# State scan laid out as (channel half, state) by (8 sequences, 128 channels), half of the sequences' state kept in PSUM

## The edit

The state becomes (channel half, state) on the partitions by (8 sequences, 128 channels). A decay's matmul streams 128 columns instead of 64, and a fill has four of them instead of eight. Sequences 0 to 3 ("near") keep their state in SBUF as before, with one multiplication and one addition of 512 columns a step. Sequences 4 to 7 ("far") keep theirs in PSUM: VectorE multiplies from one bank into another, TensorE accumulates the drive onto it, and ScalarE copies the sum to SBUF for the read-out. A drive matmul takes the two sequences of a group together, 36 rows deep, with zeros beside the blocks of `u_mov`. Stores and loads are cut by channel half, and the order of the stores, the next group's head, the softplus, the gate and the projection are laid out anew. Semaphores of the last mixture of experts are shared with the first.

```diff
-        STORES = 2 + 3 * TILES * PARTS
+        STORES = 2 + 2 * TILES * PARTS * 2
+        DT_STORES = TILES * PARTS * 2
...
-        decay = [at("decay", [P, PAIRS, CH // 2, DI, 2], skip=q * PAIRS * CH * DI * 4) for q in range(2)]
-        a_stat = at("a_stat", [P, DI // QD, P], BF16)
-        dt_mov = at("dt_mov", [P, PAIRS * CH, DI // QD], BF16)
-        u_mov = at("u_mov", [P, 2, 2 * SUB, DI], BF16)
+        decay = [at("decay", [P, NSEQ, CH // 2, P, 2], skip=q * NSEQ * CH * P * 4) for q in range(2)]
+        a_stat = at("a_stat", [P, QUAD, P], BF16)
+        dt_mov = at("dt_mov", [P, NSEQ * CH, QUAD], BF16)
+        u_mov = at("u_mov", [P, 2, 2, 2 * SUB, P], BF16)
...
+        near = at("h", [P, 2, SIDE, P])
+        far_sb = at("h", [P, 2, SIDE, P], skip=2 * SIDE * P * 4)
...
-                for dd in range(8):
-                    m = pe.matmul(bank[:, f % 2, dd * 64:(dd + 1) * 64], a_stat[rows, kb * 8 + dd, :], dt_mov[rows, :, kb * 8 + dd],
-                                  start=True, stop=True)
+                for dd in range(4):
+                    dq = kb * 4 + dd
+                    m = pe.matmul(bank[:, f % 2, dd * P:(dd + 1) * P], a_stat[rows, dq, :], dt_mov[rows, :, dq], start=True, stop=True)
                 m.then_inc(ss["arg"], 1)
 
-            def drive(s_):
+            def drive(s_, rg, to, fresh):
 
                 sc, tq = divmod(s_, SUB)
-                if tq == 0:
-                    pe.wait_ge(ss[f"u_in{sc % 2}"], 16 * 6 * (sc // 2 + 1))
+                rows = slice(64 * rg, 64 * rg + 2 * ROWS_K)
+                for pp in range(2):
+                    m = pe.matmul(bank[:, to, pp * DI:(pp + 1) * DI].rearrange("p (s d) -> p s d", s=2), b_stat[rows, sc % 2, pp * SUB + tq, :],
+                                  u_mov[rows, sc % 2, :, pp * SUB + tq, :], start=fresh and pp == 0, stop=True, skip_group_check=True)
+                return m
+
+            def drive_near(s_):
+                if s_ % SUB == 0:
+                    pe.wait_ge(ss[f"u_in{s_ // SUB % 2}"], 16 * 12 * (s_ // SUB // 2 + 1))
                 if s_ >= 2:
-                    pe.wait_ge(ss["h"], 2 * (s_ - 1))
-                for pair in (0, 2, 1, 3):
-                    pg, pp = divmod(pair, 2)
-                    rows = slice(64 * pg, 64 * pg + ROWS_K)
-                    m = pe.matmul(bank[:, 2 + pg + 2 * (s_ % 2), pp * DI:(pp + 1) * DI], b_stat[rows, sc % 2, pp * SUB + tq, :],
-                                  u_mov[rows, sc % 2, pp * SUB + tq, :], start=True, stop=True)
-                m.then_inc(ss["b"], 1)
-
-            def read_out(s_):
+                    pe.wait_ge(ss["h_near"], s_ - 1)
+                drive(s_, 0, 2 + s_ % 2, True).then_inc(ss["b_near"], 1)
+
+            def drive_far(s_):
+
+                if s_:
+                    pe.wait_ge(ss["ah_far"], s_)
+                drive(s_, 1, 4 + s_ % 2, s_ == 0).then_inc(ss["h_far"], 1)
+
+            def columns(s_, seq):
+                lo = 16 + QUAD * (s_ % SLOTS * NSEQ + seq) - 16 * (s_ // SLOTS % 2)
+                return c_flat[:, lo:lo + QUAD]
+
+            def read_out(s_, far_side):
 
                 c, tt = divmod(s_, CH)
-                pe.wait_ge(ss["h"], 2 * (s_ + 1))
-                if tt in (0, 8):
-                    pe.wait_ge(ss["cs"], 4 * c + 2 + 2 * (tt // 8))
-                if tt == 0 and c >= 2:
-                    pe.wait_ge(ss["t_norm"], c - 1)
-                for pair in range(PAIRS):
-                    lo = tt * P + pair * QUAD
-                    m = pe.matmul(bank[QUAD * pair:QUAD * (pair + 1), 6 + c % 2, 0:DI], c_flat[:, lo:lo + QUAD],
-                                  hstate[:, s_ % 2, pair, :], start=tt == 0, stop=tt == CH - 1, skip_group_check=True)
-                m.then_inc(ss["y"], 1)
+                if s_ % SUB == 0:
+                    pe.wait_ge(ss["cs"], 2 * (s_ // SUB + 1))
+                if far_side:
+                    pe.wait_ge(ss["h_copy"], s_ + 1)
+                else:
+                    pe.wait_ge(ss["h_near"], s_ + 1)
+                    if tt == 0 and c >= 2:
+                        pe.wait_ge(ss["t_norm"], c - 1)
+                state = far_sb if far_side else near
+                for n in range(SIDE):
+
+                    m = pe.matmul(bank[QUAD * n:QUAD * (n + 1), 6 + c % 2, far_side * P:(far_side + 1) * P], columns(s_, SIDE * far_side + n),
+                                  state[:, s_ % 2, n, :], start=tt == 0 and not far_side, stop=tt == CH - 1, skip_group_check=True)
+                m.then_inc(ss["y_far" if far_side else "y_near"], 1)
 
...
             for s_ in range(SEQ):
                 c, tt = divmod(s_, CH)
+                due = range(fills_by(tt - 1) if tt else 0, fills_by(tt)) if c + 1 < NCH else ()
                 if s_ + 1 < SEQ:
-                    drive(s_ + 1)
+                    drive_near(s_ + 1)
                 if s_:
-                    read_out(s_ - 1)
-                if c + 1 < NCH:
-                    for k in range(fills_by(tt - 1) if tt else 0, fills_by(tt)):
-                        fill((c + 1) * FILLS + k)
-                if c and tt == 4:
+                    read_out(s_ - 1, 0)
+                for k in due[:1]:
+                    fill((c + 1) * FILLS + k)
+                if s_ >= 2:
+                    read_out(s_ - 2, 1)
+                if s_:
+                    drive_far(s_)
+                for k in due[1:]:
+                    fill((c + 1) * FILLS + k)
+                if c and tt == 3:
                     turn(c - 1)
                 if c and tt == 6:
                     project(c - 1)
-            read_out(SEQ - 1)
+            read_out(SEQ - 1, 0)
+            read_out(SEQ - 2, 1)
+            read_out(SEQ - 1, 1)
...
+            def copy_far(s_):
+
+                act.wait_ge(ss["h_far"], s_ + 1)
+                if s_ + 1 < SEQ:
+
+                    act.wait_ge(ss["ah_far"], s_ + 1)
+                if s_ >= 2:
+                    act.wait_ge(ss["y_far"], s_ - 1)
+                act.activation(far_sb[:, s_ % 2, :, :], side(4 + s_ % 2), ACT.Copy).then_inc(ss["h_copy"], 1)
+
...
             def advance(s_):
 
                 c, tt = divmod(s_, CH)
+                of = decay[c % 2][:, :, tt // 2, :, tt % 2]
+                now, b = s_ % 2, (s_ + 1) % 2
                 if tt == 0:
                     dve.wait_ge(ss["decay"], FILLS * (c + 1))
                 if s_ >= 2:
-                    dve.wait_ge(ss["y"], s_ - 1)
-                for n in range(2):
-                    of = slice(2 * n, 2 * n + 2)
-                    if s_:
-                        dve.wait_ge(ss["h"], 2 * s_ - 1 + n)
-                    dve.tensor_tensor(hstate[:, s_ % 2, of, :], hstate[:, (s_ + 1) % 2, of, :], decay[c % 2][:, of, tt // 2, :, tt % 2], ALU.mult)\
-                       .then_inc(ss["ah"], 1)
-                dve.wait_ge(ss["b"], s_ + 1)
-                for n in range(2):
-                    of = slice(2 * n, 2 * n + 2)
-                    dve.wait_ge(ss["ah"], 2 * s_ + 1 + n)
-                    now = hstate[:, s_ % 2, of, :]
-                    dve.tensor_tensor(now, bank[:, 2 + n + 2 * (s_ % 2), :].rearrange("p (a d) -> p a d", d=DI), now, ALU.add)\
-                       .then_inc(ss["h"], 1)
+                    dve.wait_ge(ss["y_near"], s_ - 1)
+                if s_:
+                    dve.wait_ge(ss["h_near"], s_)
+                dve.tensor_tensor(near[:, now, :, :], near[:, b, :, :], of[:, 0:SIDE], ALU.mult).then_inc(ss["ah"], 1)
+                if s_:
+                    dve.wait_ge(ss["h_far"], s_)
+                    if s_ >= 2:
+                        dve.wait_ge(ss["h_copy"], s_ - 1)
+                    dve.tensor_tensor(side(4 + now), side(4 + b), of[:, SIDE:NSEQ], ALU.mult).then_inc(ss["ah_far"], 1)
+                dve.wait_ge(ss["b_near"], s_ + 1)
+                dve.wait_ge(ss["ah"], s_ + 1)
+                dve.tensor_tensor(near[:, now, :, :], side(2 + now), near[:, now, :, :], ALU.add).then_inc(ss["h_near"], 1)
...
-                sp.wait_ge(ss["b_round"], PARTS * (g + 1))
-                for j in range(PARTS):
-                    for b in range(PAIR):
-                        for ii in range(2):
-                            sp.dma_start(bp_scr[ii * 32:(ii + 1) * 32, pg, b, j, pp, :, :],
-                                         b_parts[q][:, j, ii, 2 * b:2 * b + 2, :].rearrange("p k e -> p (k e)")).then_inc(done, 16)
+                sp.dma_start(xd_scr[:, :, 2 * g:2 * g + 2, :].rearrange("p h b t -> p h (b t)"), xd[:, q, :, :]).then_inc(done, 16)
                 for part in range(PARTS):
                     sp.wait_ge(ss["dt_round"], PARTS * g + part + 1)
                     for i in range(TILES):
                         b, ii = divmod(i, 2)
-                        sp.dma_start(dtp_scr[ii * 8:(ii + 1) * 8, part, b, g, :, :], dt_parts[:, q, part * TILES + i, :]).then_inc(done, 16)
+                        for h in range(HALVES):
```

(123 more changed lines are left out.)

296 lines of the change are left out of this document (159 added, 137 removed).

## What the kernel has to compute

```python
xz = x @ W_in
x_ssm, z = jnp.split(xz, 2, axis=-1)
...
x_conv = jax.nn.silu(jnp.transpose(xc, (0, 2, 1)))
ssm = x_conv @ W_x
Bm = ssm[..., :d_state]
Cm = ssm[..., d_state:2 * d_state]
dt = jax.nn.softplus(ssm[..., -1:] + dt_bias)
A = -jnp.exp(A_log)
...
def step(h, inp):
    xt, Bt, Ct, dtt, det = inp
    h = jnp.where(det, jax.lax.stop_gradient(h), h)
    A_bar = jnp.exp(A[None] * dtt[:, :, None])
    h = A_bar * h + dtt[:, :, None] * Bt[:, None, :] * xt[:, :, None]
    yt = jnp.einsum('bdn,bn->bd', h, Ct)
    return (h, yt)
...
y = y + D * x_conv
y = y * jax.nn.silu(z)
return y @ W_out
```

## Baseline

| | |
|---|---|
| time, median of 3 runs | 2601.86 us (2590.88 to 2603.49) |
| the profiled execution: time, span | 2596.42 us, 2594.5 us |
| TensorE, VectorE, ScalarE, GpSimd busy, share of the span | 84%, 57%, 35%, 8% |
| the cutting into parts and its stores, 1303 to 1465 us (two stages of the table) | TensorE busy 26.6 of 39.7 us, then 38.9 of 122.5 us |
| decay loads and the first chunk's decays, 1465.1 to 1502.7 us | TensorE busy 30.7 of 37.6 us |
| the scan's 256 steps, 1502.7 to 2315.3 us | 812.6 us: TensorE busy 795.7, VectorE 654.9, ScalarE 287.0; granted clock 0.50 |

### Its profile

How to read it: one execution, slowest core, us unless ns; L and a number is a source line. 1 busy time by engine, 2 the same in 40 slices (tenths; PEclk the granted TensorE clock), 3 DMA queues, 4 the chain that set the end, 5 groups by cost and what they waited for, 6 DMA issues and landing times.

```text
span 2594.5 us, 42156 instructions
## 1 busy us (share of the span) xinstructions
PE 2170.8 (84%) x15732; PEld 1453.2 (56%) x15732; DVE 1466.8 (57%) x3752; ACT 917.7 (35%) x1505; POOL 197.4 (8%) x215
## 2 busy tenths in 40 slices
PE   2799967778765778999955399999999999969997
PEld 1577744445543555677733266666666666627775
DVE  5733356565664554233355277788778877873332
ACT  1444323334322333443323343333333333304331
POOL 0400000000000000000022200000000000000000
PEclk9899978778986777999977555555555555559998
DMA  6000022220003221000012421111111111120000
GB/s 230 1 1 0 1 54 54 53 50 5 1 22 66 54 53 44 1 0 0 1 56 77 99 41 38 34 34 34 38 34 34 34 38 34 27 80 1 0 0 16
DMA packets 174896, 93.34 MB, mean 36 GB/s; under 512 B 91824, under 2 KB 168544, under 8 KB 173920
## 3 DMA queue, kind: packets, MB, share of 16 engines
q1 hardware_dynamic: 173224, 91.09, 14.2%
q10 hardware_dynamic: 1536, 0.40, 0.1%
HBM read 68.09 MB, written 22.96 MB: 35 GB/s over the span
## 4 chain that ended last, share of the span: by engine, by line
PE 58%; issue 27%; DVE 7%; DMA 2%; SPq 2%; POOL 2%; ACT 1%; ACTq 0%; POOLq 0%; DVEq 0%
PE bank L1138 16%; PE bank L1166 9%; PE bank L815 9%; PE bank L798 9%; PE bank L1152 4%; DMA arena<-arena 1%; PE bank L1090 1%; PE bank L466 1%; DVE arena L490 1%; PE bank L522 1%; PE bank L567 1%; POOL rstd L261 1%; PE bank L1180 1%; DVE y L279 1%; SPq L1533 1%
## 5 line engine op out<-in xcount | busy, mean ns | idle before, releaser
L1138 PEld LDWEIGHTS bank<-arena 18*128 18x128 bf16 x4096 | 412.0, 117 | 240.5 <-ACT arena L1268 142.4
L1138 PE MATMUL bank<-arena 18*128 18x64 bf16 x4096 | 479.9, 283 | 50.8 <-DMA arena<-dtp_scr 47.0
L1268 ACT ACTIVATE arena<-bank 128x512 f32<-128x512 f32 x512 | 302.5, 597 | 500.8 <-PE bank L1138 500.8
L815 PEld LDWEIGHTS bank<-arena 128*128 128x128 f32 x3520 | 417.8, 196 | 57.7 <-issue 40.2
L1435 DVE TENSOR_TENSOR arena<-arena 128x512 f32<-128x512 f32 x512 | 331.3, 688 | 206.2 <-PE bank L1166 150.8
L815 PE MATMUL bank<-arena 128*128 128x128 f32 x3520 | 423.5, 280 | 16.5 <-DVE y L983 14.6
L798 PE MATMUL bank<-normed_t,arena 128*128 128x512 f32 x896 | 408.7, 605 | 7.3 <-DVE arena L926 4.4
L980 DVE SCALAR_TENSOR_TENSOR y<-bank,gates,y 128x128 f32<-128x128 f32 x480 | 135.2, 344 | 349.1 <-PE bank L815 347.3
L1442 DVE TENSOR_TENSOR arena<-bank,arena 128x512 f32<-128x512 f32 x512 | 327.7, 681 | 0.0
L1166 PE MATMUL bank<-arena 128*32 128x256 f32 x2048 | 276.9, 634 | 2.1 <-DVE arena L1442 2.1
L798 PEld LDWEIGHTS bank<-normed_t,arena 128*128 128x128 f32 x896 | 166.8, 194 | 188.6 <-issue 175.4
(11 more groups left out here) (266 smaller groups left out, 1980.2 us busy)
## 6 DMA issues: line engine op xcount, KB each, us to landing
arena<-q_scr SPq DMA_DIRECT2D x48, 192.0 KB
arena<-k_scr SPq DMA_DIRECT2D x48, 192.0 KB
arena<-dtp_scr SPq DMA_DIRECT2D x192, 48.0 KB
arena<-up_scr SPq DMA_DIRECT2D x128, 72.0 KB
arena<-bp_scr SPq DMA_DIRECT2D x256, 18.0 KB
arena<-in_f_up SPq DMA_DIRECT2D x2, 2048.0 KB
arena<-in_f_down SPq DMA_DIRECT2D x2, 2048.0 KB
q_scr<-arena SPq DMA_DIRECT2D x8, 384.0 KB, 2.6
```

The lines of the kernel that those rows point to most:

```text
L815: m = pe.matmul(bank[:, 4 + i % 2, t_ * D:(t_ + 1) * D], hidden(k, i, f, slice(t_ * P, (t_ + 1) * P)), down[:, (h0 + f) * D:(h0 + f + 1) * ...
L1138: m = pe.matmul(bank[:, f % 2, dd * 64:(dd + 1) * 64], a_stat[rows, kb * 8 + dd, :], dt_mov[rows, :, kb * 8 + dd], start=True, stop=True)
L1268: act.activation(to, bank[:, f % 2, :].rearrange("p (d x u) -> p x d u", d=8, u=2), ACT.Exp).then_inc(ss["decay"], 1)
```

## On the chip

Change in run time: +13.7%.

The changed kernel takes 2953.98 us (median of 4 runs, 2946.58 to 2957.41) against 2599.05 us before (median of 4): a ratio of 1.1366, 95% interval 1.1328 to 1.1404. It is 355 us slower, where 29 us were forecast.

What follows compares the result with a forecast made beforehand. TensorE was taken to pace the scan and SyncE's issue its start: 55 us later start, less 26 us from steps of 3.07 instead of 3.17 us, gives +29 us. Predicted 2630 us, 8 in 10 between 2560 and 2690.

Steps and rivals of the forecast that it cites:

- halves the decay matmuls ... which I take to hide behind the same weight load: TensorE's scan step: 8.5 decay matmuls of 128 columns, as cheap each as 64, take 0.98 us.
- the forecast gain: TensorE's scan step: halving the decay matmuls saves 0.9 us a step, part of it given back by drives and read-out.
- The clock: TensorE in the scan: the granted clock stays at 0.50.
- Near and far apart: TensorE's scan step: separate near and far drives take about 0.9 instead of 0.54 us, a two-piece read-out 1.2 instead of 1.01.
- the sum of 2.9 us: TensorE's scan step: decay matmuls, drives and read-out together come to about 2.9 us.
- The way to a gain: Scan: decay matmuls beside drives in other rows, no late load, 2.8 us a step, start 50 us later: 2557 us; faster 0.22.
- The start of the scan: Ahead of the scan: doubled stores on SyncE, less what waits and first fill absorb, start the scan about 55 us later.
- The 92 us of extra issues: SyncE ahead of the scan: 144 more stores, twelve taking 7.63 us, cost 92 us.
- the waits between groups: SyncE's queue ahead of the scan: waits of about 31 us between groups absorb part of the extra store issues.
- The shorter first fill: Ahead of the scan: the shorter first fill absorbs some 6 us more of the later start.
- SyncE's loads in the scan: SyncE in the scan: twelve drive and three decay loads take 11.3 us per four steps, 2.83 a step before row loads.

## Looking back

### Why the forecast had the direction and missed the size

**The main cause.** The change took 355 us for two reasons that add up. In the scan (260 us) TensorE, which set the pace before and after, came to 4.20 instead of 3.18 us a step: near and far drives, read-outs and fills stand apart in its order, so drives cost 1.08 instead of at most 0.54 us, the read-outs 1.16 instead of 1.01, and the halved count of decay matmuls saved nothing. In the chain of waits over the scan the drives grew by 141 us, the fills by 74 and the read-outs by 37. With only TensorE's order put back together (and ScalarE's to suit) the step was 3.55 us and the kernel 172 us faster. Ahead of the scan (93 us) SyncE issues 72 stores of parts a group instead of 36, at 0.64 us each; with the stores halved alone, as many bytes, the scan began 82 us earlier and the kernel took 87 us less. With order, stores and drive loads all put back, 273 of the 355 us were gone; the 77 that this run took beyond the kernel before beside it are not shown by a run of their own (see "What stays open").

**The step that failed: "halves the decay matmuls ... which I take to hide behind the same weight load".** The forecast took 0.115 us for the price of a matmul's weight load, and so 128 columns for as cheap as 64. It was the price of the strided stream. A fill reads `dt_mov[rows, :, dq]`, bf16 elements 64 apart before and 32 apart after. With neighbouring elements (so that a decay does not meet its own dt) and nothing else changed a fill of four went from 0.96 to 0.54 us, and in the kernel before the pitch of a matmul from 0.115 to 0.06 us, which took that kernel from 2598 to 2439 us. At the granted clock of 0.50, TensorE's lower level of 1.2 GHz, two cycles a column would be 0.107 us for 64 columns and 0.213 for 128; measured were 0.115, and 0.23 in a row of eight. As many columns in half as many matmuls therefore cost as much as before. Forecast were 0.98 us of fills a step; 457 us of the chain over 256 steps are 1.79. That term alone is off by some 200 us. The stride does not explain the loss, since the kernel before had it as well: without it in both, the changed kernel is still 361 us behind (2801 against 2439), though there SyncE's loads set the changed kernel's step. It explains why the forecast gain was missing from the sum.

The Trainium skill's page "SBUF — State Buffer" (section "Door 1: The DMA port swizzle", in a note on cachelines) says that SBUF has 16-byte cachelines, and that an access that crosses to a new line pays. The runs agree: elements 64 and 128 bytes apart streamed at half the rate of neighbours (0.115 against 0.06 us for 64 columns).

The Trainium skill's page "TensorE: Matmul & The Clock Gate" (section "The mechanism") says in its list of what overlaps that a weight load overlaps matmuls in flight only when the row group differs; a sentence above that list also excepts loads into a background weight buffer. The list by itself would put load and stream one behind the other in a fill, whose matmuls all lie in the same rows. The run of the kernel before with neighbouring elements disagrees: 16 such matmuls in 0.96 us, each with weights of its own, are 0.06 us apart, and 64 columns alone are 0.053 us at 1.2 GHz, which leaves 0.007 us for a load that does not overlap. Here the measurement decides.

**The clock: right.** It stayed at 0.50 through the scan, before and after.

**Near and far apart: right in kind.** Drives were taken at about 0.9 us and measured 1.08, the read-outs at 1.2 and 1.16. But the sum of 2.9 us had also counted on pieces overlapping, since its own terms (0.98, 0.9 and 1.2) add up to 3.08. They did not overlap, and the 4.16 us of a steady step are the plain sum of six pieces: two drives, two read-outs and two fills. The way to a gain, in which decay matmuls run beside the drives in other rows, did not come: the change's drives, 36 rows deep, reach into the rows of every fill, and in the steps read each pair of them stands alone, 0.54 us.

**The start of the scan: 55 us forecast, 93 measured.** The 92 us of extra issues were right. The step that failed is that the waits between groups would absorb 31 of them: the queue still waits 11 us twice, from 1395.7 to 1406.7 us for one, because the second group's dt comes only after the first group's stores: ScalarE's silu for the third group waits 29.8 us for the last of these, and the second group's exponentials stand behind it in program order. These waits were some 27 us before and are 22 now, so 5 us were absorbed, and another 5 us arose ahead of the first store, which came at 1348.1 instead of 1342.7 us. The shorter first fill saved nothing either: from the last store to the first addition 37.6 us before, 37.8 after.

**SyncE's loads in the scan: real, but hidden.** They were forecast to ask for 2.9 us a step. In the changed kernel TensorE asked for more, so they rarely show. With fills that read neighbouring elements they bound: the step stopped at 3.62 us, and the chain of waits ran through the loads' issue and 2.1 us of landing. With buffers released only after their four steps, the round of issue and landing counts, not only the throughput.

**What stays open.** With the pieces together and stores and drive loads halved the kernel still took 77 us more than before (2681 against 2604), 3.47 instead of 3.18 us a step. In the chain over the scan the fills had 30 us more than before and the drives 26. The traces point to the rows. The kernel before had drives 18 rows deep, in rows 0 to 17 and 64 to 81. Behind a fill in other rows they added 0.22 us to a step, which then took 2.88 us; behind a fill in their own rows they added 0.65, and a step took 3.31. The changed kernel's drives are 36 rows deep and share rows with every fill: they took 0.55 us and a steady step 3.38. Six of a chunk's 16 steps were of the short kind; half a microsecond each makes some 45 us over the 15 chunks with fills, an estimate. No run had the new layout with shallower drives, so this is what the traces suggest and not shown. Waits for loads had some 15 us more of the chain.

### What to carry to other kernels

Before counting on wider and fewer matmuls, find out whether a matmul's pitch is that of its weight load or of its moving stream: here reading neighbouring elements halved it, and as many columns in half as many matmuls saved nothing. On an in-order engine that sets the pace, keep what can run side by side next to each other; spreading pieces for the sake of other engines' waits costs the overlap. And where one queue issues every transfer, cutting an array along a new axis doubles its issues, here at 0.61 to 0.75 us each; with half as many stores of as many bytes the start came 82 us earlier.

### What the runs showed of the hardware

- A moving operand of bf16 elements 64 or 128 bytes apart took about two TensorE cycles a column at the granted clock of 0.50 (1.2 GHz): four matmuls of 128 columns 0.96 us, 0.54 us with neighbouring elements; the pitch of 64 columns 0.115 and 0.06 us.
- A weight load of 128 columns, a record of 0.127 us in the run of the kernel before with neighbouring elements, hid behind matmuls of 64 columns in the same rows: pitch 0.06 us.
- Four drives in two separate row ranges took 0.54 us next to each other, and two in one range took 0.54 us as well.
- In the kernel before, drives right behind a fill in rows that they do not use added 0.22 us to the chain, behind a fill in their own rows 0.65 us.
- A decay load of 64-byte runs took 0.98 us to issue, one of 128-byte runs 0.77; a row load of 64-byte runs 1.0 to 2.3 us within the scan where one of 1-KB rows had taken 0.6.
